# Expert weights loaded inside the routing loop of an adaLN block, on two queues instead of one

### What does this kernel compute?

```python
x = L0_attn_x                                   # (4, 4096, 1024)
mod = (silu(c) @ wmod).reshape(4, 6, 1, -1)
sa, ca, ga, sb, cb, gb = (mod[:, i] for i in range(6))
ga, gb = sign(ga) * max(|ga|, .25), sign(gb) * max(|gb|, .25)
h = layernorm(x) * (1 + ca) + sa
x = x + ga * attn_block(h, ...)                 # 16 heads, window 128, then a 4096-wide MLP
h = layernorm(x) * (1 + cb) + sb
x = x + gb * moe(h, w1, b1, w2, b2, centroids, w_route)

def moe(x, ...):
    logits = normalize(x) @ normalize(centroids).T + x @ w_route.T     # 8 experts
    gates = softmax(top2(logits))
    hid = gelu(einsum('bsd,edh->bseh', x, w1) + b1)                    # w1: 8 x 1024 x 512
    out = einsum('bseh,ehd->bsed', hid, w2) + b2                       # w2: 8 x 512 x 1024
    return einsum('bse,bsed->bsd', gates, out)
```

### Which lines change?

w1 and w2 no longer come in ahead of the loop. Both are now cut into 64 blocks of 128x512 with two staging buffers each. SyncE issues w1's loads and VectorE casts them as before; GpSimd issues w2's loads, in advance and held by their own semaphore, and ScalarE casts them (an activation with Copy). Blocks 0 and 1 of each are cast ahead of the loop, and four of each at the end of each tile's instructions, so that the last two are cast in the last tile. The loads of s_s2 for the first two tiles come ahead of w1's first. The four rows of b1 move behind the loop, ahead of the gates. TensorE waits for both cast counts at the start of the expert stage.

```diff
--- before.py
+++ after.py
@@ -1237,12 +1237,17 @@
     A.off = ck5 + 33 * 1024
     w1_bf = A.alloc("w1_bf", [128, NEXP * 8 * DEXP], BF16)
     w2_bf = A.alloc("w2_bf", [128, NEXP * 4 * D], BF16)
-    wstE = [A.alloc(f"wstE{i}", [128, 1024], F32) for i in range(2)]
+    wstE = [A.alloc(f"wstE{i}", [128, 512], F32) for i in range(2)]
+    wstE2 = [A.alloc(f"wstE2{i}", [128, 512], F32) for i in range(2)]
     b1_bf = A.alloc("b1_bf", [1, NEXP * DEXP], BF16)
 
     LWEs = [mkdma("LWEa"), mkdma("LWEb")]
+    LWE2s = [_alloc_sem("LWE2a"), _alloc_sem("LWE2b")]
+    for _s in LWE2s:
+        _s.base = 0
     LROWE = mkdma("LROWE")
     WCE = mksem("WCE")
+    WCE2 = mksem("WCE2")
     LS2s = [mkdma("LS2a"), mkdma("LS2b")]
     SU3 = mksem("SU3")
     SH2 = mksem("SH2")
@@ -1273,52 +1278,56 @@
     replicate_row(rowstE[0:1, :], rs(2), 4, 5)
     repl_e_done = REV.n
 
-    wce_i = 0
-    for e_ in range(NEXP):
-        w1e = w1_in[e_].rearrange("(kc p) n -> kc p n", p=128)
-        for k in range(8):
-            if wce_i >= 2:
-                waitr("sync", WCE, wce_i - 1)
-            sW = LWEs[wce_i % 2]
-            E.op("sync", lambda e, s=w1e, kk=k, ii=wce_i: e.dma_start(
-                wstE[ii % 2][:, 0:512], s[kk]), inc=sW.bump(16))
-            E.wait("vector", sW, sW.n)
+    lw1n = {0: LWEs[0].base, 1: LWEs[1].base}
+    lw2n = {0: 0, 1: 0}
+
+    def emit_w1_loads(i0, i1):
+        for i in range(i0, i1):
+            e_, k = divmod(i, 8)
+            w1e = w1_in[e_].rearrange("(kc p) n -> kc p n", p=128)
+            if i >= 2:
+                waitr("sync", WCE, i - 1)
+            E.op("sync", lambda e, s=w1e, kk=k, ii=i: e.dma_start(
+                wstE[ii % 2][:, :], s[kk]), inc=LWEs[i % 2].bump(16))
+
+    def emit_w1_casts(i0, i1):
+        for i in range(i0, i1):
+            e_, k = divmod(i, 8)
+            lw1n[i % 2] += 16
+            E.wait("vector", LWEs[i % 2], lw1n[i % 2])
             col = (e_ * 8 + k) * 512
-            E.op("vector", lambda e, cc=col, ii=wce_i: e.tensor_copy(
-                w1_bf[:, cc:cc + 512], wstE[ii % 2][:, 0:512]),
-                inc=WCE.bump())
-            wce_i += 1
-    for e_ in range(NEXP):
-        w2e = w2_in[e_].rearrange("(kc p) n -> kc p n", p=128)
-        for k in range(4):
-            if wce_i >= 2:
-                waitr("sync", WCE, wce_i - 1)
-            sW = LWEs[wce_i % 2]
-            E.op("sync", lambda e, s=w2e, kk=k, ii=wce_i: e.dma_start(
-                wstE[ii % 2][:, 0:1024], s[kk]), inc=sW.bump(16))
-            E.wait("vector", sW, sW.n)
-            col = (e_ * 4 + k) * 1024
-            E.op("vector", lambda e, cc=col, ii=wce_i: e.tensor_copy(
-                w2_bf[:, cc:cc + 1024], wstE[ii % 2][:, 0:1024]),
-                inc=WCE.bump())
-            wce_i += 1
...
-    wce_total = WCE.n
+            E.op("vector", lambda e, cc=col, ii=i: e.tensor_copy(
+                w1_bf[:, cc:cc + 512], wstE[ii % 2][:, :]), inc=WCE.bump())
+
+    def emit_w2_loads(i0, i1):
+        for i in range(i0, i1):
+            e_, k = divmod(i, 8)
+            w2e = w2_in[e_].rearrange("(kc p) n -> kc p n", p=128)
+            src = w2e[k // 2][:, (k % 2) * 512:(k % 2) * 512 + 512]
+            if i >= 2:
+                waitr("gpsimd", WCE2, i - 1)
+            E.op("gpsimd", lambda e, s=src, ii=i: e.dma_start(
+                wstE2[ii % 2][:, :], s), inc=LWE2s[i % 2].bump(16))
+
+    def emit_w2_casts(i0, i1):
+        for i in range(i0, i1):
+            e_, k = divmod(i, 8)
+            lw2n[i % 2] += 16
+            E.wait("scalar", LWE2s[i % 2], lw2n[i % 2])
+            col = e_ * 4096 + (k // 2) * 1024 + (k % 2) * 512
+            E.op("scalar", lambda e, cc=col, ii=i: e.activation(
+                w2_bf[:, cc:cc + 512], wstE2[ii % 2][:, :], AF.Copy),
+                inc=WCE2.bump())
+
+    emit_w2_loads(0, 64)
 
     for t in range(2):
         dma("sync", lambda e, tt=t: e.dma_start(
             s2E_ring[tt % 2][:, :], s_s2[tt, :, :]), LS2s[t % 2],
             label=("s2e", t))
+    emit_w1_loads(0, 2)
+    emit_w1_casts(0, 2)
+    emit_w2_casts(0, 2)
 
     for t in range(NT_OWN):
         if t + 2 < NT_OWN:
@@ -1326,6 +1335,7 @@
             dma("sync", lambda e, tt=t + 2: e.dma_start(
                 s2E_ring[tt % 2][:, :], s_s2[tt, :, :]), LS2s[t % 2],
                 label=("s2e", t + 2))
+        emit_w1_loads(2 + 4 * t, min(2 + 4 * (t + 1), 64))
         wdma("scalar", ("s2e", t))
         waitr("scalar", SR2, t)
         E.op("scalar", lambda e, tt=t: e.activation(
@@ -1379,6 +1389,22 @@
         E.op("vector", lambda e, tt=t: e.tensor_copy(
             route_all[:, tt * 8:(tt + 1) * 8], bf(2)[:, 256:264]),
             inc=SLGE.bump())
+        emit_w1_casts(2 + 4 * t, min(2 + 4 * (t + 1), 64))
+        emit_w2_casts(2 + 4 * t, min(2 + 4 * (t + 1), 64))
+
+    E.wait("sync", RMM, RMM.n)
+    for q in range(4):
+        if q > 0:
+            E.wait("sync", WCE, WCE.n)
+        E.op("sync", lambda e, qq=q: e.dma_start(
+            rowstE[0:1, :], b1_row[0:1, qq * 1024:(qq + 1) * 1024]),
+            inc=LROWE.bump(16))
+        E.wait("vector", LROWE, LROWE.n)
+        E.op("vector", lambda e, qq=q: e.tensor_copy(
+            b1_bf[0:1, qq * 1024:(qq + 1) * 1024], rowstE[0:1, :]),
+            inc=WCE.bump())
+    wce_total = WCE.n
+    wce2_total = WCE2.n
 
     def rtg(eng="vector"):
         E.wait(eng, SGA, SGA.n)
@@ -1489,6 +1515,7 @@
             label=("s2b", t))
 
     E.wait("tensor", WCE, wce_total)
+    E.wait("tensor", WCE2, wce2_total)
     for t in range(NT_OWN):
         if t + 2 < NT_OWN:
             waitr("sync", STE, NEXP * (t + 1))
```

### What does the profiler show before the change?

One profiled execution on the slowest core, in us unless ns is written; L12 is line 12 of the kernel. 1 busy time (PEld: TensorE's weight loads), 2 busy tenths in 40 slices (PEclk: granted clock), 3 DMA queues, 4 the chain that ended last, 5 costly groups with the idle time before them and its releaser, 6 DMA issues.

```text
span 3071.8 us, 32433 instructions; the slowest of 8 cores (3048.8 to 3071.8 us)
## 1 busy us (share of the span) xinstructions
PE 1801.2 (59%) x10437; PEld 923.9 (30%) x10437; DVE 894.8 (29%) x2008; ACT 725.9 (24%) x1576; POOL 34.9 (1%) x68
## 2 busy tenths in 40 slices
PE   0402551735666666664347777777300149999999
PEld 0100220212333333332225555555100124444443
DVE  2234224132144444443221111111222431121111
ACT  0103323222122323221002222222100332222222
POOL 0000000000000000000110000000000000000000
PEclk9855776867655555555768888888655559999999
DMA  8151111122322222213661111100256321011010
GB/s 271 60 178 53 64 55 69 55 72 69 113 69 86 87 89 69 69 49 112 186 202 42 42 42 42 42 35 28 82 163 206 114 72 35 35 44 43 35 35 31
DMA packets 107762, 249.37 MB, mean 81 GB/s; under 512 B 29865, under 2 KB 44337, under 8 KB 105550
## 3 DMA queue, kind: packets, MB, share of 16 engines
q1 hardware_dynamic: 74544, 170.20, 18.2%
q10 hardware_dynamic: 27938, 60.33, 5.0%
q0 software_dynamic: 5120, 16.78, 1.6%
HBM read 186.95 MB, written 60.32 MB: 80 GB/s over the span
## 4 chain that ended last, share of the span: by engine, by line
PE 49%; DVE 18%; DMA 15%; ACT 8%; issue 7%; ACTq 1%; DVEq 1%; SPq 0%; PEldq 0%; PEld 0%; POOLq 0%
PE bank L1525 7%; PE bank L1143 6%; PE bank L1122 6%; PE bank L1539 6%; DMA arena<-w_in 5%; PE bank L651 5%; DMA arena<-wfc2T 4%; PE bank L920 3%; PE bank L826 3%; PE bank L876 3%; DMA arena<-wmod 2%; PE bank L679 2%; ACT arena L241 2%; DVE arena L857 2%; DMA arena<-wqkvT 1%
## 5 line engine op out<-in xcount | busy, mean ns | idle before, releaser
L1143 PE MATMUL bank<-arena 128*128 128x256 bf16 x2048 | 286.8, 288 | 180.1 <-DVE arena L1056 103.7
L1143 PEld LDWEIGHTS bank<-arena 128*128 128x128 bf16 x2048 | 209.6, 103 | 270.0 <-issue 189.1
L1122 PE MATMUL bank<-arena 128*128 128x512 bf16 x1024 | 268.6, 386 | 9.9 <-ACT arena L1151 9.9
L1539 PE MATMUL bank<-arena 128*128 128x512 bf16 x1024 | 243.9, 381 | 3.6 <-DMA arena<-s_h2T 3.6
L1525 PE MATMUL bank<-arena 128*128 128x512 bf16 x1024 | 239.3, 379 | 0.0
L633 PE MATMUL bank<-ident_bf,arena 128*128 128x128 bf16 x144 | 18.2, 306 | 348.5 <-DVE arena L627 348.5
L1151 ACT ACTIVATE arena<-bank,arena 128x256 bf16<-128x256 f32 x256 | 121.0, 476 | 414.9 <-PE bank L1143 414.8
L826 PE MATMUL bank<-ident_bf,arena 128*128 128x128 bf16 x768 | 127.7, 304 | 121.3 <-ACT arena L889 121.1
L241 ACT ACTIVATE arena<-arena 128x1024 f32<-128x1024 f32 x68 | 71.7, 1054 | 487.5 <-DVE arena L948 276.9
L1552 DVE TENSOR_SCALAR arena<-arena 128x512 bf16<-128x512 f32 x128 | 62.2, 486 | 376.2 <-ACT arena L1548 376.2
L1354 PE MATMUL bank<-ident_bf,arena 128*128 128x128 bf16 x128 | 16.2, 306 | 258.8 <-DVE arena L1344 258.8
(11 more groups left out here) (163 smaller groups left out, 2074.5 us busy)
## 6 DMA issues: line engine op xcount, KB each, us to landing
arena<-wmod SPq DMA_DIRECT2D x16, 1536.0 KB, 8.8
arena<-x_ext SPq DMA_DIRECT2D x34, 512.0 KB, 6.0
arena<-wfc2T POOLq DMA_DIRECT2D x64, 256.0 KB, 4.3
arena<-wfc1T SPq DMA_DIRECT2D x64, 256.0 KB, 4.2
arena<-w_in SPq DMA_DIRECT2D x64, 256.0 KB, 2.7
arena<-w_in SPq DMA_DIRECT2D x32, 512.0 KB, 4.2
arena<-s_s SPq DMA_DIRECT2D x32, 512.0 KB, 5.0
arena<-wqkvT SPq DMA_DIRECT2D x16, 768.0 KB, 5.8
```

Of the source, the lines that this page charges most:

```text
L1122: st=tT_r[mu % 2]: e.matmul(bf(b)[:, :], st[:, l * 128:(l + 1) * 128], wfc2_bf[:, mm * 1024 + nn * 512: mm * 1024 + nn * 512 + 512], start ...
L1143: e.matmul(bf(b)[:, 0:256], wfc1_bf[:, kk * DFF + mm * 128: kk * DFF + mm * 128 + 128], zt[:, kk * 256:(kk + 1) * 256], start=(kk == 0), s ...
L1539: e.matmul(bf(b)[:, :], ht[:, ts(kk, 128)], w1_bf[:, (ee * 8 + kk) * 512:(ee * 8 + kk) * 512 + 512], start=(kk == 0), stop=False))
```

### How fast was the old version?

| what | before |
|---|---|
| time, median of 3 runs | 3074.3 us (3073.84 to 3076.35) |
| profiled execution | 3073.36 us; slowest core 3071.8 us, the others 3048.8 to 3068.7 us |
| busy share | PE 59%, PEld 30%, DVE 29%, ACT 24%, POOL 1% |
| chain that ended last | PE 49%, DVE 18%, DMA 15%, ACT 8%, issue 7% |
| chain, DMA into SBUF from the expert weights (w_in) | 5% of the span |
| HBM read, written | 186.95 MB, 60.32 MB; 80 GB/s over the span |

### What did the forecast say?

The prediction took 195 us of weight loads and casts ahead of the loop as the bound, then ScalarE's path through each tile; -195 + 97 + 9 + 2 = -87 us gave 2987 us, range 2962 to 3015 us.

### What happened to the run time?

Change in run time: -2.5%.

| | before | after |
|---|---|---|
| time, median of the runs | 3074.8 us | 3001.6 us |
| ratio to before, with its 95% interval | | 0.9747 (0.9734 to 0.9759), 74 to 82 us less |
| spans of the cores in the profiled execution | 3048.8 to 3071.8 us | 2975.3 to 2994.5 us |
| routing stage: issue of its first modulation row to the first expert matmul, mean of the 8 cores | 334.0 us | 258.3 us |

The medians are of all runs, some of which (4 of the 10 of the changed kernel) were in a slower state with the cores of one die at a lower granted clock, while every ratio, with its interval and the difference worked out from it, compares fast runs alone (median about 2997 us for the changed kernel).

What follows compares the result with a forecast made beforehand.

Steps and rivals of the forecast that it cites:

- 195 us on the path: Ahead of the tile loop: expert weight loads and casts, with the four b1 rows, take 195.0 us, which the change removes.
- 97 us back for casts inside the 16 tiles: In the tile loop: 15 tiles cost 6.4 us more each, 97 us, because the casts move into the tiles.
- 9 us for the rows of b1: Behind the loop: the four b1 rows come back at 2.3 us each, 9 us.
- 2 us for the start: Ahead of the loop: the first casts add about 2 us.
- The tile's limit: In each tile: ScalarE's third cast needs a load starting only when the first frees its buffer; ScalarE's next tile waits.
- A tile was put at 13.25 us: In the loop: own work 6.65, cast 0.6, GpSimd load 4.3, two casts 1.2 and semaphores 0.5 make 13.25 us.
- 6.65 of its own work: On ScalarE: a tile's own work, from its first operation until the store is issued, takes 6.65 us.
- a load of 4.3: On ScalarE's path in each tile: one GpSimd load of w2 takes 4.3 us to landing.
- 0.5 for semaphores: In each tile: semaphores take some 0.5 us, an estimate.
- The way to a slower kernel, loads of 13 us: In the loop: GpSimd's loads land in 13 us, a tile takes 22 us, kernel about 3118 us; chance of slower 0.03.

### Why was the prediction right?

**What was to go, went.** The prediction took the expert weights, loaded and cast ahead of the loop, for 195 us on the path, and gave 97 us back for casts inside the 16 tiles, 9 us for the rows of b1 and 2 us for the start: 87 us less, or 2987 us. Measured were 3001.6 us, 74 to 82 us less (ratio 0.9747), and in the trace 75.7 us less between the stage's first modulation row and the first expert matmul (334.0 to 258.3 us, mean of the cores).

**The main cause** is that the loads and casts of the weights lie inside the loop and that four blocks instead of two are in flight (twice the bytes while w1 comes in, as many as before while w2 does, whose blocks were of 512 KB). Before, every pair of blocks cost one round of load and cast with nothing beside it. After, half of a tile's blocks land while the tile is computed, and one round a tile is left to wait for: a tile takes 13.73 us where it took 6.81, and the 195 us ahead of the loop are gone. With the loads and casts in the loop, but one queue and the two buffers of before, the stage became 46.1 us shorter; with the second pair of buffers, its queue and its casting engine, but all loads and casts ahead of the loop, 30.5 us. The sum, 76.6 us, is close to the change's 75.7, though no run shows that the two must add.

**The second queue and the second casting engine are not what gained.** With all loads issued by SyncE and all casts on VectorE, but the same four buffers in the loop, the kernel took 3002.3 us, ratio 0.9752 against the change's 0.9747. The prediction had not claimed otherwise; it priced the path on ScalarE and GpSimd, but what costs there is two buffers for four blocks. The Trainium skill's "DMA: Bandwidth & Descriptors", section "Issuing engines are not separate DMA queues", has all issuers' transfers run on the same 16 DMA engines. This run agrees with it as far as it goes: one queue did as well as two.

**The tile's limit was named rightly but for one block.** The prediction had the third cast on ScalarE wait for a load that starts only when the first has freed its buffer, and the next tile wait for ScalarE. The third cast does wait so in each of the 15 tiles, 3.4 to 5.2 us. The fourth then waits another 0.1 to 1.4 us, because GpSimd issues its load at least 0.5 us behind the third's, and the chain goes through this fourth load. When four buffers for each weight took the wait off ScalarE, a tile fell from 13.73 to 9.57 us and the kernel to 2936.9 us.

**Two terms were sized too small.** A tile was put at 13.25 us: 6.65 of its own work, a cast of 0.6, a load of 4.3, two casts of 1.2, and 0.5 for semaphores, a figure with no row behind it. It takes 13.73 us. On average over the 15 tiles its own work took 6.74 us, the load 4.65 us (4.07 to 5.51), and casts, issue and semaphores together 2.35 us where 2.3 were put. So it is the load that was too short, taken as it was from GpSimd's loads in another stage; 15 tiles times 0.48 us are 7 us. The start was put at 2 us for the first casts, again with no row behind it. But the old load stage began while the third modulation row was still being replicated over the partitions; the loop's first operation stands on ScalarE behind that replication. From the first modulation row to the first tile's first operation 22.4 us pass (2179.66 to 2202.05 us, slowest core); the prediction's terms, 11.8 us to the old first weight load, 2 us of casts and 3.4 us for the tile's load, come to 17.2. That is 5 us. The two together are 12 us, and 87 us forecast less 75.7 us measured in the stage are 11. Neither error hid the other: both went the same way.

**The rest held.** The four rows of b1 behind the loop cost 8.3 us, from 2416.0 us to the end of their last cast at 2424.3 us, where 9 were put. The way to a slower kernel, loads of 13 us, did not come about: the median load from GpSimd landed in 4.2 us, and the longest on the chain took 5.5.

### What carries over to other kernels?

Price a streamed load inside a loop in rounds: blocks per iteration over staging buffers, less the round that lands during the iteration's own work, times one load and cast. Here four blocks on two buffers left one round a tile (13.73 us a tile), and six on two left two (14.45 us). With as many buffers as an iteration has blocks the rule leaves none, and a tile fell to 9.57 us; but the loads then took longer, and VectorE's casts still waited up to 2.6 us for theirs. A second queue changed this only through the buffers it brought. When work ahead of a loop goes, look for what had run beside it: the next item on the same engines becomes the new start.

### What did the runs show of the hardware?

The transfers' rate rose with what was in flight, and their latency with it: over the same 125 us of the stage 176 GB/s before (two blocks in flight, 2.7 us to landing for 256 KB and 4.2 us for 512 KB), 208 GB/s after (four, 4.2 us from GpSimd's queue and 5.3 us from SyncE's), 300 GB/s with four buffers for each weight (up to eight, 6.9 us from SyncE's queue by the page's median). So neither the 2.7 us nor the 176 GB/s was a property of the transfer.

Where the loads stood by themselves, ahead of the loop, the rate went with the bytes in flight and not with the number of queues. In the kernel before, with one queue and two blocks in flight, the rate (last column, GB/s) rose when w2's blocks of 512 KB followed w1's of 256 KB:

```profile
2250.00:2300.00 50.00, 0.00 (x0) 0.00 (x0) 12.80 (x30) 0.00 (x0) 0.00 (x0) 0.50 0.54 158
2300.00:2350.00 50.00, 0.00 (x0) 0.00 (x0) 13.61 (x20) 0.00 (x0) 0.00 (x0) 0.50 0.70 208
```

With two queues and four blocks of 256 KB in flight, all ahead of the loop, it was much the same as there, at 3.8 to 3.9 us to landing:

```profile
DMA packets 11795, 27.06 MB, mean 217 GB/s; under 512 B 1655, under 2 KB 1655, under 8 KB 11791
```

That is 0.5 MB in flight at 158 GB/s, and 1 MB at 208 and 217 GB/s. No run changed the block size alone.

The Trainium skill's "DMA: Bandwidth & Descriptors", section "Anatomy of one DMA — SWDGE (gpsimd) path", fits a transfer as 2.0 us and bytes over 436 GB/s, which is an estimated 2.6 us for 256 KB. GpSimd's loads in this loop took 4.2 us, and the measurement decides.
